# A two-layer state-space tower: where softplus is summed, and when z is projected

**Profiler page.** The page is one execution under the profiler, slowest core; times in us unless marked ns, Lnnn a source line. Parts: engine busy times, 40 slices in busy tenths (PEclk is TensorE's granted clock), DMA queues, the critical chain, the costliest instruction groups (busy, mean ns, idle before and its releaser), DMA issues. The chain is left out here.

```text
span 1616.8 us, 15193 instructions
## 1 busy us (share of the span) xinstructions
PE 1256.5 (78%) x4344; PEld 599.3 (37%) x4371; DVE 1314.8 (81%) x1440; ACT 966.9 (60%) x1589; POOL 1210.8 (75%) x704
## 2 busy tenths in 40 slices
PE   4776877878778776877646569998998989899464
PEld 2333323333233332423225434344444534444333
DVE  2888888988888988889968538888788788888567
ACT  5775666756656576565614566675675567556174
POOL 5879697887978879799938338698679669888141
PEclk9899899998999989899986669998999999899777
DMA  5220110211102011020033100000000000000001
GB/s 103 77 79 27 53 53 0 79 46 53 53 8 79 27 61 45 0 79 27 0 123 134 39 1 1 1 0 1 1 1 1 1 1 1 1 1 1 9 1 39
DMA packets 16269, 52.65 MB, mean 33 GB/s; under 512 B 3960, under 2 KB 10240, under 8 KB 11328
## 3 DMA queue, kind: packets, MB, share of 16 engines
q1 hardware_dynamic: 15424, 50.18, 8.6%
q0 software_dynamic: 768, 1.57, 0.8%
HBM read 49.91 MB, written 1.84 MB: 32 GB/s over the span
## 5 line engine op out<-in xcount | busy, mean ns | idle before, releaser
L656 ACT ACTIVATE ps<-delta,tok_par 128x512 f32<-128x512 f32 x384 | 257.3, 685 | 131.7 <-DVE decay L1099 87.6
L482 POOL TENSOR_TENSOR dbu<-xdt,decay 128x512 f32<-128x512 f32 x192 | 243.2, 1279 | 91.4 <-ACT decay L899 87.6
L427 POOL TENSOR_TENSOR dbu<-xdt,arena 128x1536 f32<-128x1536 f32 x85 | 301.6, 3548 | 0.2 <-issue 0.2
L1567 PE MATMUL ps<-arena,ident 128*128 128x512 f32 x512 | 268.2, 650 | 10.0 <-DVE arena L1104 10.0
L1319 DVE TENSOR_TENSOR_SCAN hs<-ps,dbu 128x512 f32<-128x512 f32 x192 | 228.4, 1210 | 12.2 <-ACT ps L891 9.4
L899 ACT ACTIVATE decay<-ps,rmax 128x512 f32<-128x512 f32 x192 | 131.1, 683 | 116.8 <-PE ps L1714 110.5
L891 ACT ACTIVATE ps<-delta,mix_par 128x512 f32<-128x512 f32 x192 | 131.7, 686 | 54.8 <-DVE hs L1319 53.9
L1099 DVE TENSOR_TENSOR_SCAN hs<-ps,dbu 128x512 f32<-128x512 f32 x129 | 148.8, 1204 | 12.7 <-ACT ps L656 12.5
L1099 DVE TENSOR_TENSOR_SCAN decay<-ps,dbu 128x512 f32<-128x512 f32 x129 | 148.7, 1203 | 11.9 <-ACT ps L656 10.3
L1567 PEld LDWEIGHTS ps<-arena,ident 128*128 128x128 f32 x512 | 104.1, 207 | 122.8 <-issue 113.5
L427 POOL TENSOR_TENSOR decay<-xdt,arena 128x1536 f32<-128x1536 f32 x42 | 147.6, 3514 | 0.0
(11 more groups left out here) (282 smaller groups left out, 2935.3 us busy)
## 6 DMA issues: line engine op xcount, KB each, us to landing
arena<-b_scratch SPq DMA_DIRECT2D x32, 1024.0 KB, 4.7
xdt<-in_L_attn_W_in SPq DMA_DIRECT2D x3, 1536.0 KB, 6.6
decay<-in_L_attn_W_in SPq DMA_DIRECT2D x3, 1536.0 KB, 6.7
out<-h SPq DMA_DIRECT2D x4, 384.0 KB, 2.6
arena<-in_L_tok_in_proj_w SPq DMA_DIRECT2D x2, 576.0 KB, 5.6
zs<-in_L_ffn_w_in SPq DMA_DIRECT2D x1, 768.0 KB, 9.4
arena<-in_L_tok_out_proj_w SPq DMA_DIRECT2D x2, 288.0 KB, 3.6
decay<-in_L_attn_W_in SPq DMA_DIRECT2D x1, 576.0 KB, 4.1
```

The source lines that it names most:

```text
L427: g.tensor_tensor(dbu_slot(i), xdt_t, row.to_broadcast([P, NC, T]), ALU.mult).then_inc(s("dbu_done"), 1)
L482: g.tensor_tensor(dbu[:, u % 2, c, :], xdt_m[:, c, :], b_m[:, c, :], ALU.mult).then_inc(s("m_dbu_done"), 1)
L656: A(bank(decay_bank(n, c)), delta2[:, it % 2, c, :], ACT.Exp, scale=A_tok[:, it // SEQS, c, n:n + 1]).then_inc(s("decay_ready"), 1)
L1567: last = mm(bank(c), ident[:, :], prod[:, n % 2, c, :], start=False, stop=n == NS - 1)
```

**Starting point.**

| what | value |
|---|---|
| time, median of 3 runs | 1618.97 us (1617.27 to 1620.0) |
| profiled execution | 1618.6 us, its span 1616.8 us |
| DVE busy | 1314.8 us (81%) |
| PE busy | 1256.5 us (78%) |
| POOL busy | 1210.8 us (75%) |
| ACT busy | 966.9 us (60%) |

**Task.**

```
xr, z  = split(rmsnorm(x) @ in_proj_w)            # 384 channels each
xr     = silu(conv4(xr) + conv_b)
dt,B,C = split(xr @ x_proj_w)                     # 12, 16, 16 columns
delta  = softplus(dt @ dt_proj_w + dt_proj_b)
h[t]   = exp(delta*A) * h[t-1] + delta*B*xr       # 16 states per channel
y      = sum over states of C*h, + xr*D
x      = x + (y * silu(z)) @ out_proj_w
```

**Patch.** Of every next pass's softplus, 1+e is written to PSUM banks (6, 5, 6) in chunks of one tile instead of to SBUF at once; the logarithm reads it there. All three sums are done by VectorE in chunks with their intermediate values in those banks: tiles 0 and 1 in state 10, tile 2 in state 11. Pool's subtraction of state 12 is gone. z is projected by TensorE in states 11, 12 and 13 instead of 9, 10 and 11, into banks (5, 6, 5) instead of (6, 5, 6), and copied by ScalarE in states 12, 13 and 14 instead of 10, 11 and 12.

```diff
-        DECAY_BANK, C_BANK, XR_BANK, Z_BANK, DTP_BANK, OUT_BANK = (3, 7), 4, (5, 6, 5), (6, 5, 6), (6, 6, 5), 6
+        DECAY_BANK, C_BANK, XR_BANK, Z_BANK, DTP_BANK, OUT_BANK = (3, 7), 4, (5, 6, 5), (5, 6, 5), (6, 6, 5), 6
+        SP_BANK = (6, 5, 6)
...
-            def softplus_rest(nx):                      # Pool
-                pool.wait_ge(s("sp_p_ready"), nx)
-                g.tensor_tensor(sp_e[:, :, :], sp_e[:, :, :], sp_l, ALU.subtract).then_inc(s("sp_summed"), 1)
...
-                    if n == 12 and it + 1 < ITS:
-                        softplus_rest(it + 1)
...
             def first_tap(nx, c):
                 act.wait_ge(s("xr_done"), NC * nx + c + 1)
-                if nx >= 2:
-                    act.wait_ge(s("sp_p_ready"), nx - 1)
-                else:
+                if nx == 1:
                     act.wait_ge(s("delta_ready"), 1)
...
-            def softplus_one_plus():
+            def softplus_logs(nx, cs):                  # ScalarE
+                for c in cs:
+                    if c == 2:
+                        act.wait_ge(s("sp_chunks"), 2 * nx - 1)
+                    act.drain()
+                    A(bank(SP_BANK[c]), sp_e[:, c, :], ACT.Identity, bias=one)
                 act.drain()
-                A(sp_u, sp_e[:, :, :], ACT.Identity, bias=one)
-
-            def softplus_log():
-                act.drain()
-                A(sp_l, sp_u, ACT.Ln).then_inc(s("sp_logs"), 1)
+                for c in cs:
+                    A(sp_l[:, c, :], bank(SP_BANK[c]), ACT.Ln).then_inc(s("sp_logs"), 1)
...
                 if n == 10:
-                    softplus_one_plus()
-                    copy_gate(nx, 0)
+                    softplus_logs(nx, (0, 1))
                 if n == 11:
-                    softplus_log()
-                    copy_gate(nx, 1)
-                if n == 12:
-                    copy_gate(nx, 2)
+                    softplus_logs(nx, (2,))
+                if n in (12, 13, 14):
+                    copy_gate(nx, n - 12)
...
-            def softplus_lost(nx):                      # VectorE
-                dve.wait_ge(s("sp_logs"), nx)
-                v.scalar_tensor_tensor(sp_l.rearrange("p c t -> p (c t)"), sp_u.rearrange("p c t -> p (c t)"), 1.0,
-                                       sp_l.rearrange("p c t -> p (c t)"), ALU.subtract, ALU.subtract).then_inc(s("sp_p_ready"), 1)
-            def softplus_total(nx):
-                dve.wait_ge(s("sp_summed"), nx)
-                v.tensor_tensor(delta2[:, nx % 2], sp_e[:, :, :], sp_r, ALU.add).then_inc(s("delta_ready"), 1)
+            def softplus_sums(nx, cs):
+                for c in cs:
+                    dve.wait_ge(s("sp_logs"), NC * (nx - 1) + c + 1)
+                    v.scalar_tensor_tensor(bank(SP_BANK[c]), bank(SP_BANK[c]), 1.0, sp_l[:, c, :], ALU.subtract, ALU.subtract)
+                dve.drain()
+                for c in cs:
+                    v.tensor_tensor(bank(SP_BANK[c]), sp_e[:, c, :], bank(SP_BANK[c]), ALU.subtract)
+                dve.drain()
+                for c in cs:
+                    v.tensor_tensor(delta2[:, nx % 2, c, :], bank(SP_BANK[c]), sp_r[:, c, :], ALU.add).then_inc(s("delta_ready" if c == NC - 1 else "sp_chunks"), 1)
...
+                if n == 10:
+                    softplus_sums(nx, (0, 1))
                 if n == 11:
-                    softplus_lost(nx)
-                if n == 12:
-                    softplus_total(nx)
+                    softplus_sums(nx, (2,))
...
                     if nx >= 1:                         # turn_for_tower, TensorE
-                        pe.wait_ge(s("z_copied"), NC * (nx - 1) + 2)
+                        pe.wait_ge(s("z_copied"), NC * nx)
...
             def gate_proj(nx, c):
-                if c < 2:
-                    pe.wait_ge(s("dtp_copied"), NC * nx + 2 + c)
+                if c == 0:
+                    pe.wait_ge(s("sp_chunks"), 2 * nx)
+                elif c == 1:
+                    pe.wait_ge(s("delta_ready"), nx + 1)
                 else:
                     pe.wait_ge(s("z_copied"), NC * nx + 1)
...
-                if n in (9, 10, 11):
-                    gate_proj(nx, n - 9)
+                if n in (11, 12, 13):
+                    gate_proj(nx, n - 11)
```

**Predicted.** VectorE was taken to set the pace in states 10 to 14: 1.6 us saved less 1.0 lost, net 0.6 us per pass, times seven about 4 us, so 1615 us, range 1605 to 1626.

**Outcome.** Run time went up by 0.84%.

The changed kernel takes 1632.74 us (median of 4 runs, 1631.69 to 1633.74) against 1619.49 us for the kernel before on the same chip: a ratio of 1.0084, 95% interval 1.0066 to 1.0101. It is slower by 13 us, and outside the predicted range of 1605 to 1626.

The account below looks back on a forecast made before the run.

Parts of the forecast that it names:

- VectorE's saving: VectorE, states 10 to 14: nine chunk operations with drains replace insertions of 8.0 us, giving back 1.6 us per pass.
- The loss behind the later copy of z: State 14: third z copy on ScalarE, ahead of the token squares, overruns 0.5 us slack; 1.0 us lost per pass.
- it only follows here and adds nothing by itself: Pool, states 10 to 14: relieved of 3.4 us per pass, but not setting the pace, so no gain counted.
- The rival: State 10: TensorE stalls behind VectorE's chunks, projections slow, decay rows late 2 to 3 us per pass; about 1630; slower 0.21.

**Why the prediction was wrong.**

The prediction said: per pass VectorE saves 1.6 us on the softplus and loses 1.0 in state 14, Pool "only follows", net 4 us saved over seven passes, 1615 us. Measured were 1632.74 us against 1619.49, 13 us slower. The gate below is VectorE's product of y with silu(z), which ends a pass and stands behind the head product of the next one's state 0; it needs TensorE's sum of Pool's last tail product (the third tile with C), and the output projection behind it needs the gate.

- **VectorE's saving was right, if small.** The nine chunk operations with their drains were put at 6.4 us in place of 8.0; they took 6.1 (3.94 and 2.15). States 10 to 13 became shorter by 13.4 us over seven passes, 1.9 per pass.
- **The loss behind the later copy of z was put too high.** 1.0 us per pass was expected in state 14; states 14 and 15 lost 3.7 us in all, 0.5 per pass. With the later projection and copies of z alone, softplus left as it was, the kernel took 1620.10 us, the same as before. So states 10 to 15 alone gave 9.7 us, more than the 4 that were forecast.
- **The step that failed is "it only follows here and adds nothing by itself", said of Pool.** VectorE wasn't the last to arrive at the gate even in the kernel before: it came 0.4 us ahead of TensorE's sum of Pool's last tail product. In the changed kernel Pool stood 3.07 us in state 11, behind the chunks, and 3.08 us in state 12, of which the last 1.2 us waited for a sum of TensorE. That ate most of the 3.42 us of the dropped subtraction and of the 2.8 us by which two of Pool's operations had been longer beside VectorE's sums (2.62 for 1.27 and 4.93 for 3.44). On the way to the gate Pool gained 0.5 us and VectorE 1.9, and the difference turned into a wait: 13.7 us ahead of the seven gates instead of 3.7. The prediction ended its sum in state 15 and had no term at the gate, neither for this wait nor for what follows.
- **The main cause of the slowdown is TensorE's clock behind the gate: 17 us.** In the changed kernel TensorE stood 1.88, 1.97 and 1.91 us in short order in front of the output projection, and the granted clock was 0.52 in the 6 us that follow, where it had been 1.00. The projection's first half took 4.21 us instead of 2.22, the transposes and ScalarE's copies behind them came late, and the scans of state 2 waited for ScalarE's decays: +17.2 us over the passes. With fourteen small matmuls put into the last two of those stands the granted clock stayed at 1.00, the projection took 2.22 us in every pass again, state 2 fell to +0.3 us and the kernel took 1618.54 us. The same matmuls in the kernel before left its time as it was (1618.71).
- **Pool's late product is the second cause, about 10 us of waits.** With Pool's product delta*u left out, the changed kernel took 1607.78 us, 25 us less; left out of the kernel before, it gave 5 us (1615.35). The stands right in front of the gate don't explain the clock by themselves, though: with the product left out they were 1.88, 0.51 and 1.28 us and the clock still fell in four of seven passes, while with the later z alone and stands of 1.87, 0.33 and 1.61 us in one pass it fell in none. What else in TensorE's earlier work decides it stays open.
- **The rival named the right engine and nearly the right time (1630 us), but most of its way there was another; that the time was near is in part luck.** It had TensorE slow behind the chunks of state 10, and from there decay rows and the copy of C late by 2 to 3 us per pass. The clock did fall there: it was 0.62 from 322 to 328 us, and the first projection of z took 3.62 us behind a stand of 5.85, which is shorter than the 7.77 us that TensorE stood around the last softplus sum in the kernel before. VectorE felt little of it: in the pass shown it did state 13 in 4.47 us without a wait, in three others it waited 0.45 us for a decay. But Pool did: its tail product of state 12 began 1.1 to 2.3 us later in each pass than the scans alone would have let it, and from there to the gate Pool had no slack. How much of the wait at the gate this makes was not measured by a run. The larger loss came at the gate, where ScalarE's copy of the turned tokens stood in line behind TensorE, ahead of the decays.

The Trainium skill, page "TensorE: Matmul & The Clock Gate", section "Loop structure matters more than you think", says that the loop nest decides whether matmuls stay at full clock, and that with waits between them they run slow. The trace agrees in kind: 4.21 against 2.22 us for the same twelve matmuls, behind three stands of 1.88 to 1.97 us.

The sums between the two traces: -9.7 us (states 10 to 15), +10.0 (state 1, the gate), +17.2 (state 2, the clock), -3.1 (state 7, where VectorE's wait for ScalarE fell from 12.0 to 9.5 us in sum), -0.8 (state 0) and +0.1 for the rest make +13.6 us from the first head product to the last. The medians differ by 13.3.

**What to carry to other kernels.**

When an engine that sets the pace gets faster, follow the gain to the next point where engines meet, and put beside it the arrival of every other engine that is needed there: here a second engine's work was 0.4 us behind, so there was almost nothing to win without moving it as well. With that engine relieved by 3.4 us per pass in both kernels, by leaving out one of its products, the change made the kernel 7.6 us faster (1607.78 against 1615.35). Work taken off an engine in a fixed program order is no gain if that engine then waits for what stands next in its order. Look at the granted TensorE clock in front of and behind every meeting point; stands of 1.88 to 1.97 us went here with matmuls of nearly twice the length behind them (4.21 for 2.22 us), and a few small matmuls placed in the stands are a cheap test. They have a price where the wait was short: in the kernel before they lengthened the waits ahead of the gate from 3.7 to 8.9 us in sum.

**What the runs showed of the hardware.**

In the changed kernel three stands of TensorE of 1.88, 1.97 and 1.91 us, with matmuls between them, lay in front of a fall of the granted clock to its lower level (0.52 in the 6 us behind) in the pass shown. In the other six passes, where it fell too, the three were 1.54 to 1.88, 1.95 to 2.69 and 1.69 to 1.92 us. With small matmuls in the last two stands it fell in none of the seven. In the kernel before, with stands of 1.13, 0.75 and 1.91 us in that pass, it fell in none either.

VectorE's operation on two SBUF tensors and Pool's held each other up. With z projected and copied later and nothing else changed, VectorE's 1536-column softplus sum began 0.04 us behind a Pool product and took 6.24 us, against 1.75 in the same pass of the kernel before; it ended 1.6 us after Pool's second operation had, so it was not served between the two. It was 6.2 us in five of the seven passes. VectorE, then Pool, in that run:

```profile
316.83 6.24 DVE L1080 SCALAR_TENSOR_TENSOR arena<-xc,arena 128x1536 f32<-128x1536 f32 x1
```

```profile
316.79 1.27 POOL L435 TENSOR_TENSOR arena<-decay,b_sb 128x512 f32<-128x512 f32 x1
318.02 3.43 POOL L427 TENSOR_TENSOR dbu<-xdt,arena 128x1536 f32<-128x1536 f32 x1
```

The Trainium skill, page "SBUF — State Buffer", section "SBUF: two separate sides", says that a VectorE operation with two SBUF inputs and a GpSimd operation that reads SBUF need the same pair of ports, which one of them holds for its whole instruction. The trace agrees (6.24 and 1.75 us), and the changed kernel's chunks with one operand in PSUM, at 0.69 us each with Pool busy beside them, took no such delay.
